# An S4D mixer and feed-forward kernel: split Toeplitz loads with another release, the last kernel values moved, and the second 512 tokens normalised by pairs

## What was changed

The Toeplitz load of a group is made in two DMAs of 16 channels each, the upper half first, with a semaphore each. For groups 1 to 6 its release is no longer the end of `within` of the group in front but the end of that group's first gelu piece. `within` does all the f32 products of the upper half first, then all the f16 products of the lower half. The kernel values of the last group are computed behind the first turn, as for the other groups; ScalarE's order is as before. The clock-keeping matmuls (3 and 8) become 5 at the end of the mixer, and in the second part 20 become 25. The residual, its statistics and its normalisation for the second 512 tokens are done in two pairs of tiles.

```diff
@@ Toeplitz load, SyncE
                 elif g >= 1:
-                    sp.wait_ge(toep_used, g)
+                    sp.wait_ge(gelu_done, J * (g - 1) + 1)
...
-                src = bass.AP(io["kpad"].tensor, g * (GC * 2 * P), [[1, P], [2 * P, GC], [1, P]])
-                sp.dma_start(toeps_full[g % 2], src).then_inc(toep_in[g % 2], 16)
+                for h in (1, 0):
+                    src = bass.AP(io["kpad"].tensor, (g * GC + h * HC) * 2 * P, [[1, P], [2 * P, HC], [1, P]])
+                    sp.dma_start(toeps_full[g % 2][:, h * HC:h * HC + HC], src).then_inc(toep_in[g % 2][h], 16)
@@ within, TensorE
-                pe.wait_ge(toep_in[g % 2], 16 * (g // 2) + 16)
-                pe.wait_ge(x_lo, g + 1)
+                pe.wait_ge(toep_in[g % 2][1], 16 * (g // 2) + 16)
                 for j in range(J):
                     if g >= 1:
                         pe.wait_ge(gelu_done, J * g - J + j + 1)
+                    for q in range(HQ, GQ):
+                        pe.matmul(psY[:, j, q], toeps_full[g % 2][:, J * q + j], xn[:, g * GC + J * q + j],
+                                  start=(q == HQ), stop=False, skip_group_check=True)
+                pe.wait_ge(toep_in[g % 2][0], 16 * (g // 2) + 16)
+                pe.wait_ge(x_lo, g + 1)
+                for j in range(J):
                     for q in range(HQ):
-                        for n, (tk, xk) in enumerate(TERMS):
+                        for tk, xk in TERMS:
                             last = pe.matmul(psY[:, j, q], toeps[g % 2][:, J * q + j, :, tk], xg[:, g % 2, xk, J * q + j],
-                                             start=(q == 0 and n == 0), stop=False, skip_group_check=True)
-                    for q in range(HQ, GQ):
-                        last = pe.matmul(psY[:, j, q], toeps_full[g % 2][:, J * q + j], xn[:, g * GC + J * q + j],
-                                         start=False, stop=False, skip_group_check=True)
+                                             start=False, stop=False, skip_group_check=True)
@@ turned_states and the loop over groups, TensorE
-                    if i == 0 and 1 <= g < G - 1:
+                    if i == 0 and g >= 1:
                         kernel_values(g)
...
-                    if g + 1 == G - 1:
-                        kernel_values(g + 1)
                     turned_states(g + 1)
                 within(g)
                 between(g)
-                if g >= G - 2:
-                    keep_clock(3 if g == G - 2 else 8)
+            keep_clock(5)
@@ second part, GpSimd
             power(NA, 1)
-            power(NX, 1)
-            scaled_mean(NX, 1)
+            for r in range(PAIRS):
+                power(NX, 1, r)
+                scaled_mean(NX, 1, r)
@@ second part, ScalarE
-                normalise_x1(1, 1, (0, 1))
+                normalise_x1(1, 1, (0, 1), 0)
                 hidden(0, 0, 4)
-                normalise_x1(1, 1, (2, 3))
+                normalise_x1(1, 1, (2, 3), 1)
@@ second part, TensorE
-            keep_clock(20)
+            keep_clock(25)
@@ second part, VectorE
                 lower(0, 0, 0)
-                add_z(1, 1)
+                residual(1, 1, 0)
                 lower(0, 0, 1)
-                x1_stats(1, 1)
+                residual(1, 1, 1)
```

More of the change, by code:

```diff
@@ L156, in mixer @@
         k_done, k_hi, k_lo, k_stored, toep_in, toep_used = (
-            sem("k_done"), sem("k_hi"), sem("k_lo"), sem("k_stored"), [sem("toep_in0"), sem("toep_in1")], sem("toep_used"))
+            sem("k_done"), sem("k_hi"), sem("k_lo"), sem("k_stored"), [[sem(f"toep_in{k}{h}") for h in range(2)] for k in range(2)], sem("toep_used"))
         turned, tin_ready, z_ready, scale_step, rec_step, y_ready, gelu_done = (
@@ L880, in turn_of @@
                 return s + 1 if r is None else s + 1 + r
-            return 1 + r if r is not None else s + 2
+            if isinstance(s, int) and s == 0:
+                return 1 + r
+            if n == NA:
+                return s + 2
+            return s + 2 + r if r is not None else s + 3
         def known(s, least):
@@ L1006, in normalise, with normalise_x1 @@
                                    bias=nmr[:, n, t:t + 1]).then_inc(ln_done[n], 1)
-            def normalise_x1(s, k, tiles):
-                normalise(NX, s, tiles, hin, xres[:, k])
+            def normalise_x1(s, k, tiles, r=None):
+                normalise(NX, s, tiles, hin, xres[:, k], r)
             def upper_h(s, k, r):
```

## The computation

```python
y = irfft(rfft(x_t, n=2*L) * rfft(K, n=2*L))[:, :, :L]      # K: s4d_kernel, L = 1024, 256 channels
attn = gelu(y_transposed, exact) @ W.T + b                   # x_t is layernorm(x), 8 batches
x = x + layernorm(attn)
h = gelu(layernorm(x) @ w1[e] + b1[e], tanh form)            # 8 experts, 256 -> 1024
x = x + layernorm(h @ w2[e] + b2[e])                         # 1024 -> 256, each on 1024 tokens
```

## Baseline

| what | us |
|---|---|
| median of three runs (lowest to highest) | 630.85 (629.99 to 642.33) |
| the profiled execution, and its span | 630.11, 628.2 |
| TensorE busy in the span | 545.4 (87%) |
| VectorE busy in the span | 513.0 (82%) |
| ScalarE busy in the span | 402.7 (64%) |
| start of `within` of groups 1, 2, 5, 6, 7 | 101.05, 116.86, 164.11, 179.98, 189.72 |
| start of `between` of groups 1, 5, 6, 7 | 106.24, 169.30, 185.17, 194.91 |
| start of the second part | 201.24 |
| VectorE busy from 101 to 117 us (of 16) | 15.28 |
| TensorE busy from 222 to 236 us (of 14) | 10.78 |

### One profiled run, no edit

One profiled execution on the slowest core, in us unless ns is written; L12 is line 12 of the kernel. 1 busy time (PEld: TensorE's weight loads), 2 busy tenths in 40 slices (PEclk: granted clock), 3 DMA queues, 4 the chain that ended last, 5 costly groups with the idle time before them and its releaser, 6 DMA issues.

```text
span 628.2 us, 15190 instructions
## 1 busy us (share of the span) xinstructions
PE 545.4 (87%) x6067; PEld 413.3 (66%) x6067; DVE 513.0 (82%) x1245; ACT 402.7 (64%) x676; POOL 150.7 (24%) x205
## 2 busy tenths in 40 slices
PE   2105199999999879999999999999999999999995
PEld 1004188888887546777777777777777777776674
DVE  4998999999984878778878878888888888888455
ACT  2779457777335376766767676676676766767652
POOL 1798422220000212222022121130212212212101
PEclk9655689999999999999999999999999999999998
DMA  6900425545595411122232223204313323100112
GB/s 219 349 27 1 112 68 135 138 133 142 140 258 192 170 34 52 50 102 75 103 101 68 77 87 116 76 33 135 110 34 101 90 87 103 43 9 26 34 35 68
DMA packets 71938, 61.76 MB, mean 98 GB/s; under 512 B 1920, under 2 KB 69696, under 8 KB 71872
## 3 DMA queue, kind: packets, MB, share of 16 engines
q1 hardware_dynamic: 71872, 60.83, 31.4%
HBM read 52.17 MB, written 8.65 MB: 97 GB/s over the span
## 4 chain that ended last, share of the span: by engine, by line
PE 61%; DVE 4%; ACT 1%; POOL 1%; issue 0%; DVEq 0%; POOLq 0%
PE ps_f L1186 25%; PE ps_a L1169 25%; PE ps_z L1148 6%; PE ps_yT L1137 2%; PE ps_hT L1158 2%; POOL rstd_c L963 1%; DVE xres L1309 1%; DVE stats_c L1315 1%; ACT big L1005 1%; DVE hT L1345 0%; DVE stats_c L1275 0%; DVE zproj L1269 0%; DVE big L1288 0%; ACT a L1022 0%; DVE big L1341 0%
## 5 line engine op out<-in xcount | busy, mean ns | idle before, releaser
L1186 PE MATMUL ps_f<-big,a 128*128 128x256 f16 x1536 | 187.3, 273 | 0.0
L1169 PE MATMUL ps_a<-hT,big 128*128 128x512 f16 x768 | 186.2, 379 | 0.1
L1186 PEld LDWEIGHTS ps_f<-big,a 128*128 128x128 f16 x1536 | 150.9, 98 | 28.3
L1022 ACT ACTIVATE a<-ps_a,b_now 128x512 f16<-128x512 f32 x128 | 88.0, 687 | 121.1 <-PE ps_a L1169 120.6
L1350 DVE TENSOR_TENSOR a<-big,a 128x512 f16<-128x512 f32 x128 | 87.1, 689 | 72.2 <-ACT big L1025 71.8
L963 POOL TENSOR_TENSOR rstd_c<-var,minus_half_c 128x4 f32<-128x4 f32 (+1 forms) x51 | 61.8, 1211 | 336.3 <-DVE var L1257 336.3
L1169 PEld LDWEIGHTS ps_a<-hT,big 128*128 128x128 f16 x768 | 75.0, 98 | 64.5 <-DVE hT L1345 0.4
L1025 ACT ACTIVATE big<-ps_a,b_now 128x512 f32<-128x512 f32 x128 | 87.2, 681 | 0.0
L442 PE MATMUL psT<-constants,tab 128*128 128x128 f32 x96 | 19.0, 330 | 52.7 <-DVE tab L613 43.2
L442 PEld LDWEIGHTS psT<-constants,tab 128*128 128x128 f32 x96 | 12.1, 163 | 57.3 <-DVE tab L613 43.9
L1148 PE MATMUL ps_z<-wp,yT 128*128 128x256 f16 x384 | 47.2, 273 | 1.1 <-DVE zproj L1269 0.6
(11 more groups left out here) (194 smaller groups left out, 866.3 us busy)
## 6 DMA issues: line engine op xcount, KB each, us to landing
big<-in_L_ffn_w_dram SPq DMA_DIRECT2D x16, 1024.0 KB, 5.2
big<-in_L_attn_x_dram SPq DMA_DIRECT2D x8, 1024.0 KB, 12.1
big<-kpad SPq DMA_DIRECT2D x4, 2048.0 KB, 10.2
temps<-kpad SPq DMA_DIRECT2D x4, 2048.0 KB, 10.2
trig<-in_L_attn_x_dram SPq DMA_DIRECT2D x16, 512.0 KB, 5.4
out_dram<-big SPq DMA_DIRECT2D x15, 512.0 KB, 2.9
b<-in_L_ffn_b_dram SPq DMA_DIRECT2D x8, 128.0 KB, 4.6
kpad<-big SPq DMA_DIRECT2D x32, 4.0 KB
```

The source lines that it names most:

```text
L1022: act.activation(a16[:, k % 2, 0, f], ps_a[:, f % A_BANKS], ACT.Gelu_apprx_tanh, scale=1.0 / W_SCALE, bias=b)
L1169: last = pe.matmul(ps_a[:, f % A_BANKS], w1[k // 2][:, wk, h, f * P:(f + 1) * P], hT[:, k % 2, xk, h].rearrange("p t n -> p (t n)"), start ...
L1186: last = pe.matmul(ps_f[:, r, t], a16[:, k % 2, ak, f, tokens], w2[k // 2][:, wk, f], start=(t == 0 and f == 0 and n == 0), stop=(t == 1 a ...
```

## Measured

The kernel now needs 4.9% more time.

The changed kernel takes 662.06 us (658.50 to 666.99, six runs) against 631.34 us before: ratio 1.0493, 95% interval 1.0467 to 1.0519. It is slower by 5%, 12 us above the top of the forecast range. The profiled execution has a span of 658.3 us against 628.2. Some runs of the kernel before, here and beside the experiments, and some of the kernel with the second part alone, were in a slower state with a lower granted clock (up to 651 us); the ratios leave these out, the medians and ranges do not.

The account below looks back on a forecast made before the run. It took the mixer as bound by a loop from gelu piece to gelu piece through the later Toeplitz load: about +14 in the mixer, about 1 gained in the second part, net +13, so 630.85 becomes 644.0 us, range 638 to 650.

Parts of the forecast that it names:

- Which load release is earlier: Mixer: the releasing gelu piece ends at 111.74, the load went out at 106.72, so it starts 5 us later.
- What the wait costs directly: Mixer loop: upper half lands after 5.1 to 6.6 us; 17.5 us a group, 1.7 more, in five groups: about +9.
- the forecast's way to a gain: Mixer: upper half lands in 5 us, whole in 8; loop stays at 15.8 us, only second part changes: 630.
- The clock: Mixer: durations of the kernel before were summed, with no term for a fall of TensorE's clock.
- The last two groups: End of mixer: last values ahead of the releasing gelu piece, about +3.5 in group 6; late last load, 1 to 2 more.
- The second part: After the mixer: normalisation TensorE waits 3.06 us for can start by 1.9 us sooner, leaving a gain of about 1.

## Afterwards

### Why the prediction was wrong

The kernel was forecast at 644 us and took 662.06. The main cause of the loss is the load's later release, and it acts in two ways: TensorE waits for the load, which was forecast, and behind these waits its granted clock falls to half, which was not.

**Which load release is earlier: right, and it is the main cause.** The forecast said that the first gelu piece of the group in front comes some 5 us after the end of that group's `within`, so that the load goes out later. The loads of group 1 are issued at 95.89 us instead of 91.03. With that one wait put back in the changed kernel, it took 632.56 us, ratio 0.9978 to the kernel before (0.9936 to 1.0021), against 662.06 us with it. The loss of some 30 us needs this wait.

**What the wait costs directly: right.** The upper half was to land 5.1 to 6.6 us after the release and all of the load after 10.2. In group 4 of the changed kernel the load is issued at 156.29 us and TensorE gets the upper half at 162.23 (5.9 us) and the lower at 166.60 (10.3 us). This also rules out the forecast's way to a gain, halves landing in 5 and 8 us. A group was to take 17.5 us instead of 15.8. With TensorE's idle stretches filled by useless products, so that the clock hardly fell, groups 1 to 4 were 17.45 to 17.6 us apart, and that kernel took 647.46 us against a forecast net of 644. In the changed kernel TensorE's idle time from 95 us on grew by 9.7 us, and its waits for the load by as much (11.8 us instead of 1.9).

**The clock: the step that failed.** The forecast summed the durations of the kernel before as if TensorE would keep its full clock, and had no term for its fall, neither in the sum nor as a way to a slower end. Waits of 1.6 us ahead of `within` were followed by falls of the granted clock from 1.00 (2.4 GHz) to 0.50 (1.2 GHz), and then the same 128 products of `between` took 7.09 us instead of 3.79 in two of the groups. From 95 us to the end of the mixer TensorE was busy for 121.1 us instead of 99.8 with the same work: 21.3 us, two thirds of the loss by this count. Filling the idle stretches, with the load as late as ever, gave back 14.6 us (647.46 against 662.06), about half of the loss; it left the clock to fall in one group, where a wait of 1.33 us remained, and at the very end. So these two measures put the clock at about half to two thirds of the loss, and more than the 12 us by which the forecast range was missed. With the late release alone on the kernel before, whole loads and all, the waits were 32.1 us but TensorE's busy time grew by 64 us, and the kernel took 723.2 us.

The Trainium skill, in "TensorE: Matmul & The Clock Gate", section "HAM oscillation — how this bites in real kernels", describes this pattern: a wait for a DMA between short bursts of matmuls drops the clock, and the burst that follows runs cold, again in every round of a loop. The traces here agree in kind: `between` went from 3.79 to 7.09 us in groups 2 and 5, behind a wait for the load, and back to 3.79 in group 2 with the waits filled. They differ in two points. The waits of the example there are 3 to 5 us long, and here waits of 1.58 to 1.66 us were followed by a fall; and it was not every round, as group 4 kept its clock behind a wait of 1.58 us.

**The last two groups: the place was right, the size only in part.** The forecast gave 3.5 us to the last values being computed behind a turn, ahead of the gelu piece that releases the load of group 6, and 1 to 2 us to the late load of the last group, all by order of work. Both delays happened. The load of group 6 goes out 4.7 us after the end of `between` in the changed kernel, at half clock. At full clock it goes out after 3.4 us in the kernel with the filled idle stretches, and after 2.9 us with the last values and the clock-keeping products as before, so the move of the values is worth some 0.6 us there and not most of 3.5. The last values' stores are issued right behind that load, at 200.56 us, and the last load goes out only at 210.00 us, 9.4 us later, where it was 2.4 before (176.44 to 178.87). The forecast had no clock here either: the first 80 products of the last group took 9.8 us behind a wait of 2.50 us, and 5.3 us with the last values and keepers as before. That kernel took 656.13 us, some 6 us less; in its profiled execution the clock fell in two other groups instead, so how much of the 6 us is order and how much is clock stays open.

**The second part: right.** A gain of about 1 us was forecast, from a normalisation that TensorE waits for; that wait went from 3.06 to 1.04 us. The part lasts 425.6 instead of 427.0 us, and alone on the kernel before it gave a ratio of 0.9935 (0.9891 to 0.9979).

**Could the new order of the products be the cause instead? No.** All f32 products in a row and then all f16 ones took 3.79 and 1.56 us at full clock in groups 1 to 6 when the load was released as before. In the last group of that kernel the clock fell, but with the last values and the clock-keeping products back too it stayed at 1.00 there as well, and that kernel took 629.78 us with halves and order unchanged. And the clock fell with the old order of the products and the late release.

### What to carry to other kernels

Where a change makes TensorE wait once per round of a loop, price the wait and then, as a slower case, the work behind it at half clock; here the waits added 9.7 us of idle time and TensorE, at the slower clock, was busy for 21.3 us more, and a forecast with the first alone missed. Releases are compared by their place in time in the trace, not by how early in the program their producer seems: a later stage's first piece can come long after an earlier stage's end. To tell a late input from its clock cost, fill the wait with useless products into a free bank and leave the release alone.

### What the runs showed that was not expected

- Short waits were followed by a fall of the clock, but not each time. In the changed kernel the waits of 1.58 (group 1), 1.66 (group 2) and 1.64 us (group 5) ahead of 32 f32 products were; in group 4 an equal one was not, as its timeline shows. With the last values and clock-keeping products as before, group 4 waited 1.57 us and its clock did fall.

```profile
156.29 1.86 SPq L219 DMA_DIRECT2D big<-kpad  x2
...
162.23 3.79 PE L493 MATMUL psY<-xn,big 128*128 128x64 f32 x32 [1.58 <-DMA big<-kpad]
166.60 1.57 PE L500 MATMUL psY<-big 128*128 128x64 f16 x48 [0.58 <-DMA big<-kpad]
168.10 3.79 PE L518 MATMUL psY<-big,tab 32*128 32x56 f32 x128
```

- So which groups lose their clock is not settled by the length of the wait alone. What else decides it, these runs leave open. The changed kernel's six runs spread from 658.5 to 667.0 us, and the mean granted clock goes down from 0.914 to 0.895 as the time goes up.
- Three clock-keeping products of 0.82 us in all stood ahead of the last group's products in the kernel before. Without them and with the last values moved, the clock fell in the last group with the release late, and with the release early as well, where the wait ahead of it was one of 0.76 us for gelu.
